# Attention and FFN block on one core: preparation with maxima by transposition, MXFP4 codes on 16-bit halves, and the first heads issued among the first queries

**Profile.** How to read it: one execution, slowest core, us unless ns; L and a number is a source line. 1 busy time by engine, 2 the same in 40 slices (tenths; PEclk the granted TensorE clock), 3 DMA queues, 4 the chain that set the end, 5 groups by cost and what they waited for, 6 DMA issues and landing times.

```text
span 1158.4 us, 25222 instructions
## 1 busy us (share of the span) xinstructions
PE 926.9 (80%) x9659; PEld 773.0 (67%) x9659; DVE 814.2 (70%) x1563; ACT 728.2 (63%) x1447; POOL 554.8 (48%) x687
## 2 busy tenths in 40 slices
PE   2532673898989898989898989898989898988664
PEld 1421462777868686868686868686868787877542
DVE  1548685777777777777777777877777878776622
ACT  1422642676777777676767686858586868685714
POOL 2339452364646464645455554636363636362201
PEclk9856887898989998999899989898989999999876
DMA  4420111121121212121212121212121212121000
GB/s 130 116 56 20 46 46 38 29 54 48 38 66 34 68 32 71 30 66 36 55 49 52 44 54 43 51 50 53 43 60 38 65 38 62 31 59 35 10 10 9
DMA packets 67159, 56.02 MB, mean 48 GB/s; under 512 B 15896, under 2 KB 65760, under 8 KB 67040
## 3 DMA queue, kind: packets, MB, share of 16 engines
q1 hardware_dynamic: 66128, 53.99, 18.0%
q10 hardware_dynamic: 912, 0.43, 0.1%
HBM read 16.62 MB, written 4.19 MB: 18 GB/s over the span
## 4 chain that ended last, share of the span: by engine, by line
PE 55%; ACT 20%; DVE 10%; issue 9%; POOL 4%; DMA 1%; SPq 1%; POOLq 0%; ACTq 0%; DVEq 0%
PE bank_l L1131 17%; PE bank_b L1131 13%; PE bank_f L1131 11%; ACT quant L806 5%; PE bank_o L1131 5%; PE bank_m L1313 4%; ACT bank_l L735 3%; DVE nmax L1009 2%; PE bank_b L1262 2%; ACT pt_hi L740 2%; ACT quant L815 2%; DVE pt_lo L848 1%; ACT quant L811 1%; DVE quant L1106 1%; ACT rows L749 1%
## 5 line engine op out<-in xcount | busy, mean ns | idle before, releaser
L735 ACT ACTIVATE bank_l<-bank_l,small 128x512 f32<-128x512 f32 x256 | 169.0, 660 | 190.8 <-PE bank_l L1131 189.4
L848 DVE SCALAR_TENSOR_TENSOR pt_lo<-bank_l,pt_hi 128x512 f16<-128x512 f32 x256 | 174.2, 686 | 90.6 <-ACT pt_hi L740 90.3
L1009 DVE TENSOR_REDUCE nmax<-bank_m 128x2 f32<-128x512 f32 x256 | 176.1, 688 | 83.0 <-PE bank_m L1313 79.8
L643 POOL TENSOR_TENSOR rp<-qraw,trig 128x512 f32<-128x512 f32 x64 | 83.7, 1307 | 207.0 <-ACT qraw L781 196.6
L740 ACT ACTIVATE pt_hi<-bank_l 128x512 f16<-128x512 f32 x256 | 152.2, 595 | 25.1 <-PE bank_o L1131 20.8
L1131 PE MATMUL bank_l<-rows,pick 128*128 128x256 bf16 x512 | 147.8, 289 | 0.0
L1131 PE MATMUL bank_l<-q,k_hi 128*128 128x256 f16 x512 | 105.6, 291 | 36.4 <-DVE pt_lo L848 22.8
L1131 PE MATMUL bank_o<-c_hi,pt_hi 128*128 128x65 f16 x1024 | 127.7, 200 | 7.1 <-DVE pt_lo L848 4.7
L1131 PE MATMUL bank_l<-late,k_hi 128*128 128x256 f16 x512 | 104.7, 289 | 28.9 <-DVE pt_lo L848 15.8
L658 POOL TENSOR_TENSOR late<-quant,late 128x512 f16<-128x512 f32 x64 | 73.7, 1162 | 112.7 <-ACT late L821 112.7
L1131 PE MATMUL bank_o<-c_lo,pt_hi 128*128 128x65 f16 x1024 | 127.3, 199 | 0.0
(11 more groups left out here) (214 smaller groups left out, 2743.5 us busy)
## 6 DMA issues: line engine op xcount, KB each, us to landing
q<-stage_c SPq DMA_DIRECT2D x64, 128.0 KB, 2.4
q<-stage_r SPq DMA_DIRECT2D x256, 32.0 KB, 1.9
late<-stage_c SPq DMA_DIRECT2D x64, 128.0 KB, 2.4
late<-stage_r SPq DMA_DIRECT2D x256, 32.0 KB, 1.9
xb<-L_attn_x_in SPq DMA_DIRECT2D x16, 256.0 KB, 2.9
out<-ob SPq DMA_DIRECT2D x16, 256.0 KB, 2.7
xf<-L_attn_x_in SPq DMA_DIRECT2D x15, 256.0 KB, 2.9
wo_n<-L_attn_w_o_in SPq DMA_DIRECT2D x4, 512.0 KB, 4.7
```

Source lines behind the costliest of these rows:

```text
L643: pool.tensor_tensor(r[:], u[:], trig[:, 0:1, :].to_broadcast([P, 2, S]), ALU.mult).then_inc(qr_parts, 1)
L735: act.activation(l_bank[h % 2][:], l_bank[h % 2][:], ACT.Exp, scale=inv_s).then_inc(probs_ready, 1)
L848: return dve.scalar_tensor_tensor(out=dst, in0=src, scalar=factor, in1=high, op0=ALU.mult, op1=ALU.subtract)
L1009: dve.tensor_reduce(nmax[:, h // QUAD % 2, :, h % QUAD], m_bank[:].rearrange("p (t s) -> p t s", t=QT), AX.X, ALU.max, negate=True).then_i ...
```

**Timings so far.**

- median of 3 runs: 1160.34 us (1160.09 to 1160.8)
- the profiled execution: 1160.23 us, span 1158.4 us
- PE busy: 926.9 us (80%)
- DVE busy: 814.2 us (70%)
- ACT busy: 728.2 us (63%)
- POOL (GpSimd) busy: 554.8 us (48%)
- mean granted TensorE clock: 0.907 of full speed
- POOL rp L648, mean of 64: 1334 ns

**Computes.**

```
for x of shape (16, 256, 256):                        # 16 batches, 256 tokens, 256 channels
    h   = layernorm(x)
    c_q = rms(h @ w_q_down.T) * q_norm_w              # 192 wide
    c_kv = rms(h @ w_kv_down.T) * kv_norm_w           # 64 wide
    q   = [c_q @ w_q_nope.T, rope(c_q @ w_q_rope.T)]  # 16 heads of 128 + 64
    k   = [c_kv @ w_k_nope.T, rope(h @ w_k_rope.T)]
    v   = c_kv @ w_v_up.T
    x   = x + softmax(q k^T * scale) v @ w_o.T
    h   = layernorm(x)
    x   = x + gelu(h @ mxfp4(up) + up_bias) @ mxfp4(down) + down_bias

mxfp4(w): in blocks of 32 along K: s = 2 ** (floor(log2(max|w|)) - 2)
          code = digitize(|w/s|, [.25 .75 1.25 1.75 2.5 3.5 5]) -> {0 .5 1 1.5 2 3 4 6}
          w ~ sign(w) * code * s
```

**Patch.** Five things change in the preparation. (1) The maxima over partitions go by a PE transposition (mT), a DVE reduction, and a PE product of a 2x128 matrix of ones with a diagonal (mB); GpSimd's reductions go, and the scale of w_k_rope is put into kscale at KT. (2) The codes are found on the upper 16 bits of the scaled weights: ACT's Sign and Abs and GpSimd's two products go, DVE does scaled, signs, levels (eight short passes for each 1024 columns) and values in halves. (3) The up matrix has tiles of its own and is loaded at once; the maximum of the folded weights is taken in four parts. (4) bound moves from batch 0 into the prologue. (5) The queries of groups three and four stand in the prologue behind S0, S1 and PV0, the queries of group two around group one's maxima, M and B. Some places in the lists of the regular batch change too (PV15 before downA, KT before cT, x2T before Qr2, up3 before M1, bias and lo of DVE).

```diff
-    ("S", 0, 0), ("M", 4, 0), ("S", 1, 0), ("downA", 0, -2), ("PV", 15, -1), ("down", 0, -2), ("~dnT", 0, 0),
-    ("~dnT", 1, 0), ("~dnT", 2, 0), ("M", 5, 0), ("S", 2, 0), ("xT", 0, 1), ("OT", 0, -1), ("PV", 0, 0),
+    ("S", 0, 0), ("M", 4, 0), ("S", 1, 0), ("PV", 15, -1), ("downA", 0, -2), ("down", 0, -2), ("~dnT", 0, 0),
+    ("~dnT", 1, 0), ("M", 5, 0), ("S", 2, 0), ("~dnT", 2, 0), ("xT", 0, 1), ("OT", 0, -1), ("PV", 0, 0),
...
-    ("S", 13, 0), ("~n", 3, 0), ("up", 3, -1), ("Qc", 3, 1), ("M", 1, 1), ("M", 2, 1), ("M", 3, 1),
+    ("S", 13, 0), ("up", 3, -1), ("M", 1, 1), ("~n", 3, 0), ("M", 2, 1), ("Qc", 3, 1), ("M", 3, 1),
+    ("S", 14, 0), ("PV", 12, 0), ("S", 15, 0), ("PV", 13, 0), ("~mT", 3, 0), ("B", 0, 1), ("PV", 14, 0),
+    ("~mB", 3, 0), ("~dnB", 1, 0),
...
-    ("ln1", 0), ("wd", 0), ("ln1x", 0), ("xT", 0), ("wd", 1), ("tab", 0), ("D", 0), ("D", 1), ("mb", 0),
-    ("scale", 0), ("ra", 0), ("mb", 1), ("rb", 0), ("scale", 1), ("ma", 0), ("ra", 1), ("ma", 1), ("rb", 1),
-    ("wscale", 0), ("cT", 0), ("upT", 0), ("wsplit", 0), ("upT", 1), ("KT", 0), ("wsplit", 1), ("Qr", 0),
-    ("rope", 0), ("Qc", 0), ("mc", 0), ("rhi", 0), ("rlo", 0), ("mr", 0), ("upT", 2), ("wsplit", 2), ("upT", 3),
-    ("M", 0), ("M", 1), ("M", 2), ("M", 3), ("max", 0), ("max", 1), ("max", 2), ("max", 3), ("bias", 0),
-    ("B", 0), ("shift", 0), ("Qr", 1), ("rope", 1), ("wsplit", 3), ("Qc", 1), ("mc", 1), ("rhi", 1), ("rlo", 1),
-    ("mr", 1), ("blocks", 0), ("abs", 0), ("Qr", 2), ("rope", 2), ("Qc", 2), ("mc", 2), ("Qr", 3), ("rhi", 2),
-    ("rlo", 2), ("mr", 2), ("rope", 3), ("Qc", 3), ("mc", 3), ("rhi", 3), ("rlo", 3), ("mr", 3), ("levels", 0),
-    ("levels", 1), ("levels", 2), ("levels", 3), ("levels", 4), ("levels", 5), ("levels", 6), ("ub", 0),
-    ("M", 4), ("M", 5), ("M", 6), ("M", 7), ("max", 4), ("max", 5), ("max", 6), ("max", 7), ("bias", 1),
-    ("B", 1), ("shift", 1),
+    ("wd", 0), ("ln1", 0), ("mT", 0), ("ln1x", 0), ("xT", 0), ("wd", 1), ("krmax", 0), ("mB", 0), ("D", 0),
+    ("D", 1), ("scale", 0), ("scale", 1), ("ma", 0), ("upT", 0), ("upT", 1), ("upT", 2), ("KT", 0), ("mb", 0),
+    ("upT", 3), ("blocks", 0), ("ub", 0), ("bound", 0), ("tab", 0), ("rb", 0), ("mT", 2), ("mB", 2),
+    ("scaled", 0), ("mb", 1), ("cT", 0), ("ra", 1), ("wmax", 0), ("ma", 1), ("signs", 0), ("ra", 0),
+    ("wmax", 1), ("rb", 1), ("wmax", 3), ("mr", 0), ("wmax", 2), ("wscale", 0), ("scaled", 1), ("mT", 1),
+    ("mB", 1), ("signs", 1), ("wsplit", 0), ("wsplit", 1), ("Qr", 0), ("rope", 0), ("levels", 0), ("Qc", 0),
+    ("mc", 0), ("rhi", 0), ("levels", 1), ("rlo", 0), ("Qr", 1), ("rope", 1), ("mc", 1), ("Qc", 1), ("M", 0),
+    ("M", 1), ("M", 2), ("M", 3), ("max", 0), ("max", 1), ("max", 2), ("max", 3), ("B", 0), ("bias", 0),
+    ("wsplit", 2), ("wsplit", 3), ("shift", 0), ("rhi", 1), ("S", 0), ("exp", 0), ("mr", 1), ("lo", 0),
+    ("Qr", 2), ("rlo", 1), ("S", 1), ("exp", 1), ("hi", 0), ("Qc", 2), ("hi", 1), ("lo", 1), ("PV", 0),
+    ("values", 0), ("rope", 2), ("mc", 2), ("Qr", 3), ("rhi", 2), ("M", 4), ("rlo", 2), ("max", 4), ("mc", 3),
+    ("max", 5), ("mr", 2), ("Qc", 3), ("rope", 3), ("rhi", 3), ("rlo", 3), ("M", 5), ("M", 6), ("M", 7),
+    ("max", 6), ("max", 7), ("bias", 1), ("values", 1), ("shift", 1), ("B", 1), ("mr", 3),
 ]
...
     for kind, k in PROLOGUE:
-        if (kind, k, 1) in order:
+        if (kind, k, 0) in order or (kind, k, 1) in order:
             task(Batch(0), (kind, k))
-        elif kind not in FRONT_TASKS:
+        elif kind not in TASKS:
             prep_task((kind, k))
     for b in range(0, B + 2):
         for kind, k, d in order:
             if kind[0] == "~":
                 if b == 0:
                     prep_task((kind[1:], k))
-            elif Batch(b + d).real():
+            elif Batch(b + d).real() and (b + d > 0 or (kind, k) not in PROLOGUE):
...
-        w_nat = quant[:, 0:2048]
-        w_T = quant[:, 2048:4096]
-        w_c = quant[:, 4096:6144]
-        w_x = quant[:, 6144:8192]
+        q_words = q_0[:].rearrange("p h w s -> p (h w s)").bitcast(F32)
+        w_nat = [q_words[:, 0:2048], quant[:, 0:2048]]
+        w_T = [q_words[:, 2048:4096], quant[:, 2048:4096]]
+        w_x = [late[:, 4096:6144], quant[:, 4096:6144]]
+        l_a, l_b = (quant[:, 6144 + 1024 * i:7168 + 1024 * i].bitcast(I16) for i in range(2))
+        l_c = sb("l_c", [P, 2048], I16)
         w_16 = sb("w_16", [P, 2048], BF16)
+        w_s = w_16[:].bitcast(I16).rearrange("p (n e) -> p n e", e=BLOCK)
...
-                elif kind == "blocks":
-
-                    pool.wait_ge(blocks_ready, k + 1)
-                    pool.tensor_tensor(blocks_of(w_x), blocks_of(w_T), spread(blk[:, 2, :]),
-                                       ALU.mult).then_inc(x_scaled, 1)
-
-                    pool.wait_ge(sign_ready, k + 1)
-                    pool.tensor_tensor(blocks_of(w_16[:]), blocks_of(w_16[:]), spread(blk[:, 3, :]),
-                                       ALU.mult).then_inc(step_ready, 1)
...
-                elif kind == "abs":
-
-                    act.wait_ge(prep_act, prep_count(prep_at["upT" if k == 0 else "dnT", 3]))
-                    if k:
-                        act.wait_ge(prep_filled, prep_at["upB", CT - 1] + 1)
-                    act.activation(w_16[:], w_T, ACT.Sign).then_inc(sign_ready, 1)
-                    act.wait_ge(x_scaled, k + 1)
-                    act.activation(w_x, w_x, ACT.Abs).then_inc(x_abs, 1)
...
-                dve.wait_ge(max_given, k + 1)
+                i = prep_at["mT", k]
+                dve.wait_ge(prep_filled, i + 1)
+                step(dve.tensor_reduce(mr[:], prep_bank(i)[0:2, 0:P], AX.X, ALU.max))
+                dve.sem_inc(prep_dve, 1)
+                dve.tensor_scalar(diag[:], ident[0:2, 0:2], mr[:], None, ALU.mult).then_inc(max_turned, 1)
+                i = prep_at["mB", k]
+                dve.wait_ge(prep_filled, i + 1)
+                step(dve.tensor_copy(mx[:, 2 * k + 8:2 * k + 10], prep_bank(i)[:, 0:2]))
+                dve.sem_inc(prep_dve, 1)
...
+            def scale_rope():
+
+                dve.wait_ge(wd_loaded, 16 * 4)
+                step(dve.tensor_reduce(mx[0:ROPE, 0:1], wd_n[0:ROPE, 2, :], AX.X, ALU.max,
+                                       apply_absolute_value=True))
+                m, _m = over_partitions(0)
+                scale_of(m, small[:, 32:33], inv_kr, 1.0)
+                step(dve.memset(kscale[0:KVC], UP))
+                dve.tensor_scalar(kscale[KVC:P], small[KVC:P, 32:33], UP, None, ALU.mult).then_inc(kscale_ready, 1)
+                dve.wait_ge(kscale_ready, 1)
 
...
+            def part_max(i):
+
+                rows, w, at = ((QB, wf_b, 0), (P, wf_a, 0), (P, wf_a, 1024), (QB, wf_b, 1024))[i]
+                last = max(prep_at[("mb", "ma", "ra", "rb")[i], k] for k in range(2))
+                dve.wait_ge(prep_dve if i < 2 else prep_act, prep_count(last))
+                step(dve.tensor_reduce(wm[0:rows, i:i + 1], w[0:rows, at:at + 1024], AX.X, ALU.max,
+                                       apply_absolute_value=True))
+
             def scale_weights():
 
-                dve.wait_ge(prep_dve, sum(j[2] == "dve" for j in prep))
-                dve.wait_ge(prep_act, prep_count(prep_at["rb", 1]))
-                step(dve.tensor_reduce(mx[:, 2:3], wf_a, AX.X, ALU.max, apply_absolute_value=True))
-                step(dve.tensor_reduce(mx[0:QB, 3:4], wf_b[0:QB], AX.X, ALU.max,
-                                       apply_absolute_value=True))
-                m, m2 = over_partitions(1)
-                step(dve.tensor_tensor(m, m, m2, ALU.max))
+                step(dve.tensor_reduce(mx[:, 2:3], wm[:], AX.X, ALU.max))
+                m, _m = over_partitions(1)
...
+                elif kind == "scaled":
+
+                    h = slice(32 * (k % 2), 32 * (k % 2) + 32)
+                    step(dve.tensor_tensor(blocks_of(w_x[k // 2])[:, h, :], blocks_of(w_T[k // 2])[:, h, :],
+                                           spread(blk[:, 2, h]), ALU.mult))
+                elif kind == "signs":
+
+                    if k // 2 == 1:
+                        dve.wait_ge(prep_filled, prep_at["upB", CT - 1] + 1)
+                    h = slice(32 * (k % 2), 32 * (k % 2) + 32)
+                    w = w_T[k // 2].bitcast(I16).rearrange("p (n e x) -> p n e x", e=BLOCK, x=2)[:, h, :, 1]
+                    half = blk[:, 3, :].bitcast(I16).rearrange("p (n x) -> p n x", x=2)[:, h, 1]
+                    dve.tensor_scalar(w_s[:, h, :], w, -0x8000, None, ALU.bitwise_and).then_inc(signs_cut, 1)
+                    dve.wait_ge(signs_cut, k + 1)
+                    dve.tensor_tensor(w_s[:, h, :], w_s[:, h, :], half.unsqueeze(2).to_broadcast([P, 32, BLOCK]),
+                                      ALU.bitwise_or).then_inc(signed, 1)
                 elif kind == "levels":
 
-
-                    i = k % len(MIDPOINTS)
-                    if i == 0:
```

(141 more changed lines are left out.)

46 lines of the change are left out of this document (10 added, 36 removed), and 12 rows, old and new, of tables (ACT_ORDER, PE_ORDER).

**After the run.** The edit saved 6.0% of the run time.

The kernel takes 1090.84 us (median of 4 runs, 1087.23 to 1091.15) where it took 1160.21; the ratio is 0.9396, with a 95% interval of 0.9375 to 0.9418. The change takes 69.4 us.

What follows compares the result with a forecast made beforehand. TensorE was taken to bound the regular batches, waits the part ahead; -9 - 18 - 38 - 9 + 11 = -63 us put S14 of batch 0 at about 142 us and, with batches left at 59.5 us, the kernel at 1098 us (1078 to 1124).

Steps and rivals of the forecast that it cites:

- The regular batch stays at 59.5 us: Regular batches, S14 to S14: TensorE's work stays the same, so each of 15 batches still takes 59.5 us.
- 9 us come off in the opening, with the reduction off GpSimd: Opening, VectorE's maximum ahead of the layernorm and GpSimd's power 5.74 us late: 9 us go.
- 18 us go with the two maxima near the end of batch 0: Near the end of batch 0: waits of 6.91 and 5.53 us and the steps around them go, 18 us.
- 38 us by narrow passes and heads behind the queries: Between batch 0's logits and maxima: 16-bit halves and first heads behind the queries hide 38 us of delay.
- 9 us by the down matrix: Preparation, passes for the down matrix's codes: they shrink by 9 us.
- 11 us added: VectorE in the preparation: signs, scaled products and maxima in PSUM add some 11 us.
- The other side: Regular batches: new list places open a 4.5 us wait in each of 15, 67 us, ending at 1165 us; slower 0.04.

**Why the prediction was right on the time, and wrong on three of its steps.**

The kernel went from 1160.2 to 1090.8 us; 1098 us had been forecast, from 63 us saved in the preparation, up to the logits of head 14 in batch 0 (S14), and none in the regular batches. S14 came 48.3 us earlier (at 156.4 us, where 142 had been forecast), and from there to S14 of batch 15 another 21.8 us went (58.1 us for a batch instead of 59.5). Taken at x2T, the transposition ahead of the FFN, which has all of the preparation behind it, the 69.4 us split into some 42 us by the first one (244.4 against 202.2 us) and some 26 us from there to the last one, 15 batches on; 1 us lies behind it. The forecast put too much into the one part and nothing into the other; that the two misses nearly cancel is luck.

**The main causes, with the numbers that show them.** In the preparation it is the narrow codes: with the compares on 32-bit values back alone the kernel took 1111.6 us, 20.7 us more. In the regular batches it is TensorE's clock: with one entry moved back alone, so that the ten matmuls of Qc3 (queries of the next batch) no longer stand in the gap that the FFN leaves TensorE, it took 1113.9 us, 23.0 us more; and with only that gap's new order (Qc3's place and VectorE's order of max, poly and gelu) put into the old kernel it went down to 1138.7 us, 22.2 us less. That it is the clock, and not the order as such, one run shows within itself: with the reductions back on GpSimd, one regular batch fell to a mean clock of 0.97 and took 59.4 us, where the others, with the same lists, took 57.9 at 1.00. Batches of the kernel before at 0.97 took 59.5 to 59.8 us, so the ten matmuls' place in idle time is worth at most some 0.4 us a batch by itself.

**"The regular batch stays at 59.5 us": this step failed.** The forecast read the moved entries of the lists as work that stays the same, and as a risk. The work did stay the same, but its rate did not. Before, PE is busy for 1.39 of 5.40 us while it waits for the maxima and the probabilities, then the granted clock drops, to a mean of 0.56 over the next 5.6 us; a regular batch, x2T to x2T, took 59.5 to 60.2 us at a mean clock of 0.97 or 0.94 (the last two, without a batch behind them, less). After, PE is busy for 2.26 of 6.10 us there, the clock stays at 1.00, and the batch takes 57.9 us. The page "TensorE: Matmul & The Clock Gate" of the Trainium skill (Part 1, What's actually happening) says that the clock is gated by how busy PE has been recently and has two levels, 1.2 and 2.4 GHz; by that rule, the same matmuls in another place can run at another rate, and the trace agrees: pairs of the matmuls for the maxima (M) take 0.39 us at one level and 0.61 at the other. It could have been asked of the trace before: the clock of 0.56 stood there.

**"9 us come off in the opening, with the reduction off GpSimd": about right in size, though the first maxima come later.** VectorE started the layernorm's statistics at 3.77 us instead of 14.60, GpSimd's power no longer came 5.74 us late, and the folding of the weights began at 16.8 us, when w_k_nope had landed, instead of 29.7. With all four reductions back on GpSimd, and nothing else changed, the first queries came 6.6 us later (60.1 against 53.5 us). Against the kernel before they came later all the same (53.5 against 48.8), and so did the first logits for the maxima (M0, 71.4 against 65.0): VectorE now does blocks, bound, scaled products and signs ahead of the first queries, which the kernel before did behind the first maxima or on other engines. How much of the gain the new order gives back no run takes apart.

**"18 us go with the two maxima near the end of batch 0": right on the rows, wrong on the cause.** The waits of 6.91 and 5.53 us are gone, and the maximum that is left there, from DVE's reduction to the value on all partitions, takes 161.4 to 166.1 us. But with all four reductions back on GpSimd, at the new places, the kernel took only 6.9 us more, and 6.6 us were there at the first queries already. So the way over TensorE explains little of the 18 us. What is left is the place: before, two reductions stood near the end of batch 0 with GpSimd's rope work between them; now bound stands in the prologue, where GpSimd has time to switch, and the last maximum stands behind S14. That is argued: no run puts the new way at the old places.

**"38 us by narrow passes and heads behind the queries, 9 us by the down matrix, 11 us added": the mechanism was right, the size too large.** This is where the forecast of the preparation failed. With the compares on 32-bit values back alone the first x2T came 19.6 us later, and with S0 (the first head's logits), S1 and PV0 back behind all queries alone 1.8 us: 21.4 us together, for both matrices, where 47 had been put down. VectorE's compares and values fell from 43.9 to 29.4 us of busy time, and signs, scaled products and maxima added 16.2 us where 11 had been put down. S0 did come 15.9 us earlier, but that was order: with S0, S1 and PV0 back it came at 95.5 us, against 94.3 before and 78.4 after, and the whole kernel took 1096.4 us, a difference that the runs can hardly tell from none.

**The other side did not come.** It was feared that the new places in the lists would open a wait of 4.5 us in each batch. They closed a clock loss of some 2 us a batch instead.

**What stays open.** 11.4 us of the preparation's 42.2 are in parts that no run took apart. Whether Qc3's place alone, without VectorE's new order of max, poly and gelu, keeps the clock was not tried; nor is it known why with Qc3 there a batch still falls now and then (one batch in each of four of the changed kernels, three with the old preparation), or why its place costs 4.0 us at the first x2T.

**What to carry to other kernels.**

When a list of tasks is reordered, compare the granted clock of each stretch beside the busy times: ten independent matmuls put into a gap of PE's were worth 23 us here, a third of the change, without removing any work. Take the gain of a preparation at a mark that has all of it behind it: S14 of batch 0 gained 48.3 us here, the first x2T 42.2, as one maximum had only moved behind S14. And where one engine's passes stand ahead of everything else, look at the width of the word: it was worth 20.7 us here, the maxima's way over TensorE 6.9.

**What the runs showed of the hardware.**

The switch of GpSimd between ordinary operations and partition_all_reduce shows in its timeline in the kernel before as idle time, in both directions; the reductions themselves take 0.37 us:

```profile
184.78 0.37 POOL L566 PARTITION_ALL_REDUCE mx<-mx  x1 [5.88 <-issue]
192.14 1.14 POOL L653 TENSOR_TENSOR stage_r<-rp,stage_r 128x512 f16<-128x512 f32 x1 [6.99 <-issue]
199.05 0.37 POOL L566 PARTITION_ALL_REDUCE mx<-mx  x1 [5.77 <-issue]
```

At the start of each of these three stretches (179.1, 185.1 and 193.5 us) the trace has two MODIFY_POOL_CONFIG instructions of at most 0.08 us; the kernel after has none behind its first 1.2 us. What fills the rest of a stretch no row shows. The Trainium skill, "GPSIMD Engine Reference" (2.1 Instruction dispatch), says that the first call to freshly loaded code pays a load of about 6 us with no instruction of its own in the profile. The rows agree in size, 5.8 to 7.0 us. That these stretches are such loads is an inference.

VectorE's passes and GpSimd's operations slow each other: the same 16-bit compare took 0.83 us beside GpSimd's rope products and 0.43 us without, the sum behind it 1.63 and 0.69 us, and in the run with 32-bit codes a compare took 2.1 and 1.24 us. GpSimd's four rope operations for one group took 12.0 us beside the 32-bit passes before (102.0 to 114.1), 4.7 us beside 16-bit passes after (56.5 to 61.2) and 4.0 us with no pass of the codes beside them (83.1 to 87.1). The page "SBUF — State Buffer" of the Trainium skill (SBUF: two separate sides) calls the pair of ports that the two engines share an exclusive lock, held for a whole instruction; the doubled times agree with that. So narrow passes gain twice where both engines work: they are shorter, and they hold up the other engine for less.
